# First cross attention of a decoder: scores by 64-row halves, the weight sums a phase earlier, the weight rounding five passes earlier

## The chip, the cores and the metric

One Trainium2 chip, all 8 cores. Every core runs the same program on its own share of the data and there is no exchange between cores. The time is the device time of the slowest core, in microseconds (us). An engine is named as in the profile: PE is TensorE's matmul, PEld its weight load, DVE is VectorE, ACT is ScalarE, POOL is GpSimd, SP is SyncE.

## The reference, cut to what matters

Two decoder layers run one after the other on x (2 x 2048 x 512), each with an attention, a cross attention and a feed forward. The part that is changed is the cross attention of the first layer and what is prepared in it for the feed forward behind it:

```
Q = proj(query, Wq); K = proj(key, Wk); V = proj(value, Wv)      # 16 heads of 32, 77 keys
scores = einsum('bhqd,bhkd->bhqk', Q, K) / sqrt(32)
scores = where(mask == 0, NEG_INF, scores); scores = where(causal, NEG_INF, scores)
out = einsum('bhqk,bhkd->bhqd', softmax(scores), V) @ Wo
...
def weight_quant(w):                      # of the feed forward, for w1 and w2
    scale = 1.0 / clip(mean(abs(w)), 1e-05)
    return clip(round(w * scale), -1.0, 1.0) / scale
```

## The kernel before, in words

The program is a row of phases (attention 0, cross attention 0, feed forward 0, attention 1, the rest), each closed by a barrier of all engines. A phase walks over 16 tiles of 128 rows (TB = 16). On each engine `run_stages` writes the order out: in pass i it calls the listed stages in the order of the list, each with tile i minus its lag. So an engine runs its instructions in the order of that list, in every pass, and waits at each for the semaphores it names. "Pass" below is that i.

Cross attention 0 (`l0_cross_attention`) in pass i: POOL moves tile i (L465), DVE adds it to x, takes the statistics and normalises (L496 to L509). PE turns the normalised tile (L696) and projects the queries of tile i-2 (L717). The scores of tile i-2 come in four groups j of four heads. For each group a matmul of the identity with the mask (L732) starts the bank, and one float32 matmul (L733) of all 128 rows adds the scores of four heads: the keys lie block-diagonal in `x0.keys`, 4 x 77 columns for each j. The groups use two banks in turn, so groups 2 and 3 wait until the exponentials of 0 and 1 have read theirs. DVE takes the maxima of a group (`tops`, L525), ACT its four exponentials with their sums (L643). DVE divides eight heads at a time (L534, L536), PE turns the probabilities (L744), ACT copies them (L663), PE mixes the values (L757), and PE multiplies by Wo (L707) after ACT and DVE have split the mix in a high and a low part (L670, L545).

Beside that the phase prepares the feed forward. Its weights w1 and w2, eight chunks of 128 x 2048, are loaded by SP during attention 0 (L174). ACT sums the absolute values of two chunks at the end of each of the passes 0 to 3 (`weight_sums`, L678). MEAN_AT is 5: in pass 4 DVE adds these sums up (L557), in pass 5 PE spreads them over the partitions (L779, in the bank of the out projection) and DVE makes the means and their inverses (L560 to L563). From pass 7 to 14 DVE rounds one chunk a pass (`round_weights`, L572 and L574), behind the maxima of groups 0 and 1, and POOL makes integers of it (L481). From pass 10 on, for the first eight tiles (EARLY), DVE also takes new statistics (L579, L587), and from pass 12 to 19 it normalises and quantises a tile for the feed forward (L593 to L617), in the same place of its list, with roots on POOL (L397) and integers on ACT (L684).

Attention 0 (`l0_attention`) in pass i: DVE takes statistics and normalises tile i (L223 to L229), PE turns tile i-1 (L331) and multiplies tile i-2 with three weights (L346); ACT casts the turned tile (`high_x`, L288), then squares and copies the products of tile i-2 (L296, L299, L302).

Of the kernel before, what the change touches and what calls it, by code (L numbers as in the profile page):

```python
# [12 lines left out]
P = 128  # L13
# [4 lines left out]
D = 512  # L18
# [9 lines left out]
CONTEXT_AT = 5  # L28
F = 4 * D
# [60 lines left out]
def l0_attention(nc, d, x, own, store, q_hat, gf, x0, ffn, ffn_raw, ffn_in, ident, ones, minus_half, consts):  # L90


    with ExitStack() as ctx:
# [180 lines left out]
        def _(act):  # L274
# [29 lines left out]
            def context(t, p):  # L304

                if t == CONTEXT_AT:
                    act.wait_ge(k_psum, 1)
                    act.wait_ge(keys_zero, 1)
                    for g in range(HC):
                        r = slice(g * DK, (g + 1) * DK)  # L310
                        nc.scalar.activation(x0.keys[r, :, g * K:(g + 1) * K],
                                             psG[r, 0:DC * K].rearrange("p (j k) -> p j k", j=DC),
                                             ACT.Copy, scale=float(DK) ** -0.5).then_inc(k_kept, 1)
# [8 lines left out]
            run_stages(act, [(1, high_x), (0, high_weights), (2, square_sums), (2, context)])  # L322
# [51 lines left out]
class Context:  # L374


    def __init__(self, ph):
        self.keys = ph.sb("keys", [P, DC, HC * K])
        self.values = ph.sb("values", [K, H, DK])
        self.bias = ph.sb("bias", [P, 2, K], BF16)  # L380
# [19 lines left out]
def l0_cross_attention(nc, d, x, q_hat, gf, x0, ffn, ident, identb, ones, minus_half, eps, consts):  # L400


    with ExitStack() as ctx:
# [10 lines left out]
        rstd = ph.sb("rstd", [P, 2])  # L414
        probs = ph.sb("probs", [P, 2, H, K])
# [6 lines left out]
        sums = ph.sb("sums", [P, 2, 4])  # L422
# [31 lines left out]

        flat = "p c t -> p (c t)"
        MEAN_AT = FFN_CHUNKS // 2 + 1

        AHEAD = 10

        @block.gpsimd  # L460
        def _(pool):
# [14 lines left out]
            def integers_of_weights(t, p):  # L476

                u = t - MEAN_AT - 1
                if 0 <= u < FFN_CHUNKS:
                    pool.wait_ge(scaled, u + 1)  # L480
                    nc.gpsimd.tensor_scalar(ffn.ternary(u), ffn.raw(u), -ROUND, 1.0, ALU.add, ALU.mult).then_inc(w_ready, 1)  # L481
# [7 lines left out]
            run_stages(pool, [(0, move), (0, layernorm_scale), (1, integers_of_weights), (AHEAD + 1, early(roots))])  # L489

        @block.vector
        def _(dve):
# [60 lines left out]
            def weight_means(t, p):  # L553

                if t == MEAN_AT - 1:
                    dve.wait_ge(summed, FFN_CHUNKS)
                    nc.vector.tensor_reduce(sum1[:], sums[:], AX_X, ALU.add).then_inc(sum_ready, 1)  # L557
                if t == MEAN_AT:
                    dve.wait_ge(sum_psum, 1)
                    nc.vector.tensor_scalar(mean[:], psW, 1.0 / (D * F), 1e-5, ALU.mult, ALU.max).then_inc(mean_ready, 1)  # L560
                    dve.wait_ge(mean_ready, 1)
                    nc.vector.reciprocal(w_inv[:], mean[:]).then_inc(w_inv_ready, 1)
                    nc.vector.tensor_scalar(ffn.unit[:], mean[:], 1.0 / 127.0, None, ALU.mult).then_inc(unit_ready, 1)  # L563

            def round_weights(t, p):

                u = t - MEAN_AT - 1
                if 0 <= u < FFN_CHUNKS:
                    n, part = u // 4, ffn.raw(u)
                    if u == 0:  # L570
                        dve.wait_ge(w_inv_ready, 1)
                    nc.vector.tensor_scalar(part, part, w_inv[:, n:n + 1], 1.0, ALU.mult, ALU.min).then_inc(clipped, 1)  # L572
                    dve.wait_ge(clipped, u + 1)
                    nc.vector.tensor_scalar(part, part, -1.0, ROUND, ALU.max, ALU.add).then_inc(scaled, 1)  # L574
# [27 lines left out]
            def quantise(t, p):  # L602
# [7 lines left out]
                if t == 0:  # L610
# [9 lines left out]
            run_stages(dve, [(1, low_xn), (2, tops([0, 1])), (0, weight_means), (1, round_weights),  # L620
                             (AHEAD, early(new_statistics)), (AHEAD + 2, early(new_normalise)),
                             (AHEAD, early(new_mean_and_variance)), (AHEAD + 2, early(peak)),
                             (AHEAD + 2, early(quantise)), (4, residual), (0, statistics),
# [3 lines left out]
        def _(act):  # L627
            def keep_qT(t, p):

                reached(act, qT_psum, t)  # L630
                freed(act, scores, t, DC, DC)
# [40 lines left out]
            def weight_sums(t, p):  # L672

                for u in range(2 * t, min(2 * t + 2, FFN_CHUNKS)):
                    act.wait_ge(ffn.arrived[u // 4], 64)
                    if u:
                        act.wait_ge(summed, u)
                    nc.scalar.activation(ffn.ternary(0), ffn.raw(u), ACT.Abs,  # L678
                                         accum_out=sums[:, u // 4, u % 4:u % 4 + 1]).then_inc(summed, 1)

# [2060 lines left out]
```

## Time and profile before

| what | us |
|---|---|
| median of 3 runs (lowest 1111.94, highest 1169.98) | 1112.24 |
| the profiled execution | 1109.29 |
| its span on the slowest core (core 6; the others 1100.5 to 1107.3) | 1107.5 |
| attention 0, 0 to 167.67 | 167.67 |
| cross attention 0, 167.67 to 402.51 | 234.84 |
| feed forward 0, 402.51 to 577.50 | 174.99 |
| attention 1, 577.50 to 940.00 | 362.50 |
| the rest, to 1107.50 | 167.50 |

The first three lines are for the whole program; the five below are stretches of the span, cut where the first instruction of a phase starts. Busy times overlap, so they don't add up to the span; a busy PE is one with a matmul under way, not one at its peak.

### The profile page before, as it was taken

The page shows a single profiled execution, that of the slowest core. Times are in us where ns is not written, and L with a number is a line of the kernel's source. Part 1 is how long each engine was busy: PE and PEld are TensorE (multiplying, and loading weights), DVE is VectorE, ACT ScalarE, POOL GpSimd, SP SyncE. Part 2 cuts the span into 40 slices and gives each one's busy share as a digit, 9 for nine tenths or more (in the row PEclk, how much of TensorE's full clock was granted, in tenths as well). Part 3 has the DMA queues.
Part 4 walks back from the last instruction along what each step waited for, and adds up shares of the span by engine and source line. Part 5 has one row for each costly group of instructions (what it writes and reads, how often), then busy time and mean ns, then how long its engine had stood idle before and what let it go on. Part 6 is the DMA issues. An engine that isn't in the chain of part 4 may idle for free. (4 is left out here: it accounts for less than half of the span.)

```text
span 1107.5 us, 25000 instructions; the slowest of 8 cores (1100.5 to 1107.5 us)
## 1 busy us (share of the span) xinstructions
PE 976.1 (88%) x9707; PEld 656.5 (59%) x9707; DVE 760.2 (69%) x1565; ACT 649.0 (59%) x1422; POOL 364.7 (33%) x635
## 2 busy tenths in 40 slices
PE   3999985899988957988868999999999985999996
PEld 1454434666655623444437868777778764577885
DVE  4435425679999736798936888888888883556553
ACT  3334327877656727997956666766656632327663
POOL 2433432113334306688741022232232132342000
PEclk9999997999999978998998999999999996899999
DMA  8500900000000032000001000010000000614550
GB/s 263 161 2 4 301 0 1 1 2 2 1 2 2 2 112 89 1 1 1 1 17 68 2 2 3 2 40 3 2 2 3 2 2 5 212 39 145 187 167 36
DMA packets 13454, 52.24 MB, mean 47 GB/s; under 512 B 2635, under 2 KB 2891, under 8 KB 10008
## 3 DMA queue, kind: packets, MB, share of 16 engines
q1 hardware_dynamic: 12904, 47.49, 13.2%
q10 hardware_dynamic: 432, 3.15, 1.0%
q8 instruction: 78, 1.28, 0.5%
q14 instruction: 40, 0.33, 0.1%
HBM read 49.58 MB, written 1.05 MB: 46 GB/s over the span
## 5 line engine op out<-in xcount | busy, mean ns | idle before, releaser
L643 ACT ACTIVATE x_probs<-x_banks,x_ntop 128x77 f32<-128x77 f32 x256 | 79.2, 336 | 21.3 <-DVE x_ntop L525 21.3
L1115 PE MATMUL f_banks<-store_store,f_qhT 128*128 128x512 bf16 x256 | 59.5, 387 | 2.3 <-DVE all_x L1026 1.5
L1105 PE MATMUL f_banks<-store_first,f_qxT 128*128 128x512 bf16 x128 | 41.4, 407 | 22.6 <-ACT f_qxT L1041 22.6
L2255 DVE TENSOR_TENSOR store_store<-store_store 128x1024 bf16<-128x1024 f32 x30 | 37.2, 1240 | 27.9 <-ACT store_store L2333 27.8
L643 ACT ACTIVATION_READ_ACCUMULATOR x_probs<-x_banks,x_ntop 128x1 f32 x256 | 55.3, 216 | 0.0
L990 DVE SCALAR_TENSOR_TENSOR f_hid<-f_banks,store_scale,f_b 128x512 f32<-128x512 f32 x64 | 45.4, 746 | 13.3 <-DMA f_b<-in_b_f 8.5
L1850 PE MATMUL a_banks<-a_xh,store_wh 128*128 128x128 bf16 x512 | 50.5, 222 | 3.2 <-ACT a_v L1684 1.8
L2585 PE MATMUL l_banks<-all_x,store_store 128*128 128x256 bf16 x384 | 48.4, 277 | 4.2 <-DVE all_x L2311 3.2
L1850 PE MATMUL a_banks<-a_xl,store_wh 128*128 128x128 bf16 x512 | 50.2, 221 | 0.0
L1850 PE MATMUL a_banks<-a_xh,store_wl 128*128 128x128 bf16 x512 | 50.2, 221 | 0.0
L346 PE MATMUL a_banks<-a_wh,a_xh 128*128 128x512 bf16 x192 | 50.2, 384 | 0.0
L346 PE MATMUL a_banks<-a_wh,a_xl 128*128 128x512 bf16 x192 | 50.2, 384 | 0.0
L346 PE MATMUL a_banks<-a_wl,a_xh 128*128 128x512 bf16 x192 | 50.0, 383 | 0.0
L997 DVE TENSOR_REDUCE f_ah<-f_hid 128x1 f32<-128x2048 f32 x16 | 36.6, 2285 | 16.1 <-ACT f_hid L1053 15.8
L663 ACT COPY x_pT<-x_banks 77x512 f32<-77x512 f32 x64 | 35.0, 586 | 20.4 <-PE x_banks L744 20.4
L471 POOL TENSOR_TENSOR x_var_eps<-x_mv,all_eps 128x1 f32<-128x1 f32 x16 | 3.1, 191 | 132.6 <-DVE x_mv L503 132.6
L1115 PEld LDWEIGHTS f_banks<-store_store,f_qhT 128*128 128x128 bf16 x256 | 25.3, 99 | 33.6 <-issue 3.2
L235 DVE TENSOR_SCALAR l_q_hat<-a_banks,a_rnorm 128x512 f32<-128x512 f32 x16 | 12.0, 750 | 48.2 <-POOL a_rnorm L206 48.2
L1053 ACT ACTIVATE f_hid<-f_hid 128x2048 f32<-128x2048 f32 x16 | 30.6, 1910 | 23.0 <-DVE f_hid L990 23.0
L733 PE MATMUL x_banks<-l_keys,x_qT 128*128 128x308 f32 x128 | 43.9, 430 | 0.0
L2585 PEld LDWEIGHTS l_banks<-all_x,store_store 128*128 128x128 bf16 x384 | 37.7, 99 | 10.2 <-DVE all_x L2311 4.0
L744 PE MATMUL x_banks<-all_ident,x_probs 128*77 128x128 f32 x256 | 38.3, 282 | 4.6 <-DVE x_probs L536 4.6
(416 smaller groups left out, 2927.3 us busy)
## 6 DMA issues: line engine op xcount, KB each, us to landing
store_store<-in_w_f SPq DMA_DIRECT2D x32, 512.0 KB, 4.2
store_store<-in_w_f SPq DMA_DIRECT2D x8, 1024.0 KB, 17.4
all_x<-in_x SPq DMA_DIRECT2D x16, 256.0 KB, 3.2
store_store<-in_w_x SPq DMA_DIRECT2D x4, 1024.0 KB, 9.0
store_store<-in_w_a ACTq DMA_DIRECT2D x3, 1024.0 KB, 12.2
store_store<-in_w_x0q SPq DMA_DIRECT2D x1, 1024.0 KB, 8.2
store_store<-in_w_x0k SPq DMA_DIRECT2D x1, 1024.0 KB, 11.2
store_store<-in_w_x0v SPq DMA_DIRECT2D x1, 1024.0 KB, 12.9
```

The costliest lines, as they stand in the source:

```text
L346: mm = nc.tensor.matmul(bank, s[:, p, c, :], half[:, j, c, :], start=n + c == 0, stop=n == 2 and c == DC - 1)
L643: e = nc.scalar.activation(probs[:, p, h], psS(j)[:, n], ACT.Exp, bias=ntop[:, p, h:h + 1], accum_out=total[:, p, h:h + 1])
L663: nc.scalar.copy(pT[:, g % 2].rearrange("k n t -> k (n t)"), psP(g)).then_inc(pT_ready, 1)
L733: nc.tensor.matmul(psS(j), qT[:, p, j, :], x0.keys[:, j].rearrange("p (n k) -> p n k", n=HC), start=False, stop=True).then_inc(scores, 1)
L744: mm = nc.tensor.transpose(psP(g)[:, n * P:(n + 1) * P], probs[:, p, g * HC + n, :], ident[:])
L990: nc.vector.scalar_tensor_tensor(out=hid[:, p, cols], in0=psH(n), scalar=ffn.scale[:, t:t + 1], in1=b1[:, cols], op0=ALU.mult, op1=ALU.add ...
L997: nc.vector.tensor_reduce(ah[:, p, 0:1], hid[:, p], AX_X, ALU.max, apply_absolute_value=True).then_inc(toph_ready, 1)
L1105: mm = nc.tensor.matmul(psH(n), qxT[:, p, c, :], ffn.up(c)[:, n * D:(n + 1) * D], start=c == 0, stop=c == DC - 1)
L1115: mm = nc.tensor.matmul(psY, qhT[:, p, c, :], ffn.down(c), start=c == 0, stop=c == FC - 1)
L1850: mm = nc.tensor.matmul(bank[:, j * P:(j + 1) * P], w[:, weight, c, j * P:(j + 1) * P], s[:, p, c, :], start=n + c == 0, stop=n == 2 and c ...
L2255: nc.vector.tensor_tensor(wl[:, r].rearrange("p w c t -> p (w c t)"), raw[:, r], wh[:, r].rearrange("p w c t -> p (w c t)"), ALU.subtract) ...
L2585: mm = nc.tensor.matmul(psE(j), w[:, r, 1, j], s[:, g % 2], start=f == 0 and n == 0, stop=f == FC - 1 and n == 2, skip_group_check=True)
```

## The change: what it does

In cross attention 0 the scores of a tile come in two halves q in place of four groups. A half fills both banks: bank r holds the scores of the heads whose keys lie in rows 64r to 64r+63 of the two chunks 2q and 2q+1. Each is a float32 matmul of 64 rows with 154 columns (two heads), so four of them, two rows of the array in turn, make a half. The mask is brought in by a matmul of one row of ones (`ones16`, set by POOL) for each bank; for tile 0, which has the causal mask, by the identity as before. There is one semaphore count for each half: a half waits until all exponentials that read the banks before it are done, and the maxima of both of its banks wait for the whole half. The head order in the probabilities changes with it, and the values and the rows of Wo are taken in that order.

The sums of the weights move from ACT in passes 0 to 3 of cross attention 0 to ACT in attention 0, two chunks behind each of the last four tiles (SUMS_AT = 12). Their total, the matmul that spreads it and the means are made in passes 0 and 1 of cross attention 0, and the rounding of chunk u (DVE) and its integers (POOL) in pass u+2, so in passes 2 to 9 in place of 7 to 14. The new statistics and the quantisation of the tiles keep their passes.

```diff
+SUMS_AT = TB - 4
...
+            def weight_sums(t, p):
+
+                for u in range(2 * (t - SUMS_AT), 2 * (t - SUMS_AT) + 2) if t >= SUMS_AT else ():
+                    act.wait_ge(ffn_in[u // 4], 64)
+                    if u:
+                        act.wait_ge(x0.summed, u)
+                    nc.scalar.activation(ffn.ternary(1), ffn.raw(u), ACT.Abs,
+                                         accum_out=x0.sums[:, u // 4, u % 4:u % 4 + 1]).then_inc(x0.summed, 1)
+
-            run_stages(act, [(1, high_x), (0, high_weights), (2, square_sums), (2, context)])
+            run_stages(act, [(1, high_x), (0, high_weights), (2, square_sums), (2, context), (2, weight_sums)])
...
-            run_stages(pool, [(0, move), (0, layernorm_scale), (1, integers_of_weights), (AHEAD + 1, early(roots))])
+            nc.gpsimd.memset(ones16[:], 1.0).then_inc(ones_made, 1)
+            run_stages(pool, [(0, move), (0, layernorm_scale), (2, chunk(integers_of_weights)), (AHEAD + 1, early(roots))])
...
-                        reached(dve, scores, t, j + 1, DC)
+                        reached(dve, scores, t, j // 2 + 1, 2)
...
-            run_stages(dve, [(1, low_xn), (2, tops([0, 1])), (0, weight_means), (1, round_weights),
+            run_stages(dve, [(1, low_xn), (2, tops([0, 1])), (0, once(weight_sum)), (1, once(weight_means)),
+                             (2, chunk(round_weights)),
...
+                    if q == 0:
                         reached(pe, qT_ready, t)
-                    for j in chunks:
-                        if j < 2:
-                            freed(pe, exp_ready, t, j + 3, DC, back=1)
+                        freed(pe, exp_ready, t, DC, DC, back=1)
...
+                    else:
+                        reached(pe, exp_ready, t, 2, DC)
+                    for r, rows in enumerate(pairs):
+                        if t == 0:
+                            nc.tensor.matmul(psS(r), identb[:], x0.bias[:, 0].unsqueeze(1).to_broadcast([P, HC, K]),
+                                             start=True, stop=False)
                         else:
-                            reached(pe, exp_ready, t, j - 1, DC)
-                        mask = x0.bias[:, 0 if t == 0 else 1].unsqueeze(1).to_broadcast([P, HC, K])
-                        nc.tensor.matmul(psS(j), identb[:], mask, start=True, stop=False)
-                        nc.tensor.matmul(psS(j), qT[:, p, j, :], x0.keys[:, j].rearrange("p (n k) -> p n k", n=HC),
-                                         start=False, stop=True).then_inc(scores, 1)
+                            one = slice(rows.start, rows.start + 1)
+                            nc.tensor.matmul(psS(r), ones16[one], x0.bias[one, 1].unsqueeze(1).to_broadcast([1, HC, K]),
+                                             start=True, stop=False)
+                    for c in range(2):
+                        for r, rows in enumerate(pairs):
+                            mm = nc.tensor.matmul(psS(r)[:, 2 * c:2 * c + 2], qT[rows, p, 2 * q + c],
+                                                  x0.keys[rows, 2 * q + c].rearrange("p (n k) -> p n k", n=2),
+                                                  start=False, stop=c == 1)
+                    mm.then_inc(scores, 1)
```

What stands in a row on three engines, before and now. On DVE in pass 12 of cross attention 0, before, from the maxima of groups 0 and 1 (L525) on; `store_store` is the raw weight, `x_new_xn` the tile that is quantised:

```order
303 L525 TENSOR_REDUCE x_ntop<-x_banks 128x4 x2
304 L572 TENSOR_SCALAR store_store<-store_store,x_w_inv 128x2048
305 L574 TENSOR_SCALAR store_store<-store_store 128x2048
306 L579 BN_STATS x_new_stats<-all_x 128x6
307 L593 TENSOR_SCALAR x_new_xn<-all_x,x_new_mv,x_new_rs 128x512
```

The same pass on DVE in the changed kernel:

```order
309 L547 TENSOR_REDUCE x_ntop<-x_banks 128x4 x2
310 L600 BN_STATS x_new_stats<-all_x 128x6
311 L614 TENSOR_SCALAR x_new_xn<-all_x,x_new_mv,x_new_rs 128x512
312 L63 COPY all_carried<-all_minus_half 128x1
313 L608 BN_AGGR x_new_mv<-x_new_stats 128x2
```

The two rounding instructions have left the pass. They now stand in pass 2, on DVE of the changed kernel, behind the first maxima of all:

```order
139 L538 TENSOR_TENSOR x_xl<-x_banks,x_xh 128x512
140 L547 TENSOR_REDUCE x_ntop<-x_banks 128x4 x2
141 L593 TENSOR_SCALAR store_store<-store_store,x_w_inv 128x2048
142 L595 TENSOR_SCALAR store_store<-store_store 128x2048
143 L518 TENSOR_TENSOR all_x<-all_x,x_moved 128x512
```

so from pass 2 to 9 the addition of the next tile stands behind a rounding. On ACT at the end of attention 0, tiles 12 and 13, before:

```order
60 L299 ACTIVATE a_squares,a_ss<-a_banks 128x512
61 L302 COPY store_first<-a_banks 128x512
62 L288 CAST a_xh<-a_banks 128x512
63 L296 ACTIVATE a_squares,a_ss<-a_banks 128x512
64 L299 ACTIVATE a_squares,a_ss<-a_banks 128x512
65 L302 COPY store_first<-a_banks 128x512
66 L288 CAST a_xh<-a_banks 128x512
```

and now:

```order
60 L300 ACTIVATE a_squares,a_ss<-a_banks 128x512
61 L303 COPY store_first<-a_banks 128x512
62 L329 ACTIVATE store_first,l_sums<-store_store 128x2048 x2
63 L289 CAST a_xh<-a_banks 128x512
64 L297 ACTIVATE a_squares,a_ss<-a_banks 128x512
65 L300 ACTIVATE a_squares,a_ss<-a_banks 128x512
66 L303 COPY store_first<-a_banks 128x512
67 L329 ACTIVATE store_first,l_sums<-store_store 128x2048 x2
68 L289 CAST a_xh<-a_banks 128x512
```

Two sums stand between the copy of a tile and the cast of the next but one, four times. On PE in a pass of cross attention 0, the first scores of a tile, before:

```order
228 L744 MATMUL x_banks<-all_ident,x_probs 77x128 x8
229 L732 MATMUL x_banks<-l_bias,all_identb 128x308
230 L733 MATMUL x_banks<-l_keys,x_qT 128x308
231 L732 MATMUL x_banks<-l_bias,all_identb 128x308
232 L733 MATMUL x_banks<-l_keys,x_qT 128x308
233 L707 MATMUL x_banks<-l_wh,x_ah 128x512 x4
```

and now:

```order
221 L768 MATMUL x_banks<-all_ident,x_probs 77x128 x8
222 L751 MATMUL x_banks<-l_bias,x_ones 128x308 x2
223 L755 MATMUL x_banks<-l_keys,x_qT 128x154 x4
224 L721 MATMUL x_banks<-l_wh,x_ah 128x512 x4
225 L721 MATMUL x_banks<-l_wh,x_al 128x512 x4
```

The place in the row is the same; two masks and two matmuls of 308 columns became two masks and four of 154.

## Rows read from the trace of the kernel before

**Rows 1.** The page's first part: busy time, share of the span, instructions.

```profile
PE 976.1 (88%) x9707; PEld 656.5 (59%) x9707; DVE 760.2 (69%) x1565; ACT 649.0 (59%) x1422; POOL 364.7 (33%) x635
```

**Rows 2.** Passes 2 to 16: stretch, length, busy PE, PEld, DVE, ACT, POOL, PE clock.

```profile
182.78:194.20 11.42, 7.12 (x74) 5.46 (x72) 6.46 (x17) 10.62 (x40) 1.98 (x3) 1.00 0.00 0
194.20:207.14 12.94, 9.97 (x112) 7.18 (x111) 7.24 (x18) 12.55 (x44) 1.99 (x3) 0.91 0.01 1
...
232.47:244.25 11.78, 11.78 (x126) 8.28 (x125) 8.43 (x18) 8.80 (x40) 1.98 (x3) 1.00 0.01 1
...
257.10:269.63 12.53, 12.01 (x126) 8.28 (x125) 12.18 (x21) 8.91 (x39) 4.01 (x4) 1.00 0.00 1
...
282.15:295.53 13.38, 12.22 (x126) 8.31 (x125) 12.98 (x24) 8.81 (x39) 4.01 (x4) 1.00 0.01 1
...
308.12:323.18 15.06, 13.43 (x125) 9.67 (x124) 14.39 (x30) 9.15 (x40) 6.49 (x11) 0.89 0.01 2
...
338.36:353.27 14.91, 12.48 (x126) 8.24 (x125) 14.31 (x30) 9.23 (x40) 6.34 (x11) 1.00 0.01 2
353.27:364.81 11.54, 11.54 (x125) 8.12 (x124) 10.41 (x28) 8.92 (x40) 5.17 (x13) 1.00 0.01 2
364.81:376.17 11.36, 11.36 (x122) 7.86 (x121) 8.00 (x22) 8.91 (x40) 2.69 (x9) 1.00 0.01 2
```

**Rows 3.** Timeline of pass 9: rounding on DVE, integers and the move on POOL (start, us).

```profile
270.46 1.28 DVE L572 TENSOR_SCALAR store_store<-store_store,x_w_inv 128x2048 f32<-128x2048 f32 x1
271.77 1.23 DVE L574 TENSOR_SCALAR store_store<-store_store 128x2048 f32<-128x2048 f32 x1
...
276.13 1.90 POOL L481 TENSOR_SCALAR store_store<-store_store 128x2048 bf16<-128x2048 f32 x1
276.25 2.06 DVE L509 TENSOR_SCALAR x_xn<-all_x,x_mv,x_rstd 128x512 f32<-128x512 f32 x1
...
278.45 1.63 DVE L536 TENSOR_TENSOR x_probs<-x_probs,x_inv 128x616 f32<-128x616 f32 x1
```

**Rows 4.** Timeline of pass 6, without a rounding: the same two DVE instructions.

```profile
239.31 1.17 DVE L509 TENSOR_SCALAR x_xn<-all_x,x_mv,x_rstd 128x512 f32<-128x512 f32 x1
...
240.63 0.80 DVE L536 TENSOR_TENSOR x_probs<-x_probs,x_inv 128x616 f32<-128x616 f32 x1
```

**Rows 5.** Timeline of pass 6, PE: score groups 2 and 3 of a tile.

```profile
237.41 0.30 PE L732 MATMUL x_banks<-l_bias,all_identb 128*128 128x308 bf16 x1
...
237.55 0.68 PE L733 MATMUL x_banks<-l_keys,x_qT 128*128 128x308 f32 x2
...
238.06 0.30 PE L732 MATMUL x_banks<-l_bias,all_identb 128*128 128x308 bf16 x1
```

**Rows 6.** Timeline of attention 1, PE: 16 matmuls on 64 x 64 quarters, next group.

```profile
607.92 1.10 PE L1887 MATMUL a_banks<-store_store,a_qT 64*64 64x128 f32 x32
608.95 0.66 PE L1747 MATMUL a_banks<-all_ident,a_skq 128*128 128x128 f32 x4
```

**Rows 7.** Timeline of pass 2 and 3: a weight sum on ACT, and PE behind it.

```profile
190.60 1.91 ACT L678 ACTIVATE store_first<-store_store 128x2048 bf16<-128x2048 f32 x1
...
193.13 0.31 PE L732 MATMUL x_banks<-l_bias,all_identb 128*128 128x308 bf16 x1 [2.40 <-ACT x_qT L632]
```

**Rows 8.** Timeline of attention 0: cast of tile 14, normalisation and turn of tile 15.

```profile
136.58 0.59 ACT L288 CAST a_xh<-a_banks 128x512 bf16<-128x512 f32 x1
...
140.20 0.55 DVE L229 TENSOR_SCALAR a_xn<-all_x,a_mv,a_rstd 128x512 f32<-128x512 f32 x1 [1.26 <-POOL a_rstd L195]
...
144.10 0.60 PE L331 MATMUL a_banks<-all_ident,a_xn 128*128 128x128 f32 x4
```

**Rows 9.** The end of attention 0: last copy on ACT, last instruction on DVE.

```profile
160.28 0.59 ACT L302 COPY store_first<-a_banks 128x512 f32<-128x512 f32 x1 [1.90 <-PE a_banks L346]
...
166.03 0.69 DVE L271 TENSOR_SCALAR l_gf<-a_banks 128x512 f32<-128x512 f32 x1 [4.38 <-PE a_banks L371]
```

**Rows 10.** DMA busy tenths in 40 slices of the stretch 105 to 160 us.

```profile
DMA  0001999999999999999999500000000000000000
```

More of the change, by code:

```diff
@@ L377, in __init__ @@
     def __init__(self, ph):
-        self.keys = ph.sb("keys", [P, DC, HC * K])
+        self.keys = ph.sb("keys", [P, DC, 2 * K])
         self.values = ph.sb("values", [K, H, DK])
+        self.sums = ph.sb("sums", [P, 2, 4])
+        self.summed = ph.sem("summed")
         self.bias = ph.sb("bias", [P, 2, K], BF16)
@@ L551, in residual, with weight_sum, weight_means, round_weights @@
                 nc.vector.tensor_tensor(x[:, t], psY, x[:, t], ALU.add).then_inc(x_added, 1)
[L553 to L574, printed above, removed]
+            def weight_sum():
+                dve.wait_ge(x0.summed, FFN_CHUNKS)
+                nc.vector.tensor_reduce(sum1[:], x0.sums[:], AX_X, ALU.add).then_inc(sum_ready, 1)
+            def weight_means():
+                dve.wait_ge(sum_psum, 1)
+                nc.vector.tensor_scalar(mean[:], psW, 1.0 / (D * F), 1e-5, ALU.mult, ALU.max).then_inc(mean_ready, 1)
+                dve.wait_ge(mean_ready, 1)
+                nc.vector.reciprocal(w_inv[:], mean[:]).then_inc(w_inv_ready, 1)
+                nc.vector.tensor_scalar(ffn.unit[:], mean[:], 1.0 / 127.0, None, ALU.mult).then_inc(unit_ready, 1)
+            def round_weights(u):
+                n, part = u // 4, ffn.raw(u)
+                if u == 0:
+                    dve.wait_ge(w_inv_ready, 1)
+                nc.vector.tensor_scalar(part, part, w_inv[:, n:n + 1], 1.0, ALU.mult, ALU.min).then_inc(clipped, 1)
+                dve.wait_ge(clipped, u + 1)
+                nc.vector.tensor_scalar(part, part, -1.0, ROUND, ALU.max, ALU.add).then_inc(scaled, 1)
             def new_statistics(t, p):
@@ L670, in high_a @@
                 nc.scalar.copy(ah[:, p].rearrange(flat), psV).then_inc(ah_ready, 1)
[L672 to L679, printed above, removed]
             def integers(t, p):
@@ L686, in _ @@
             run_stages(act, [(2, keep_qT), (1, high_xn), (3, keep_pT([0, 1])), (2, exponentials([0, 1])),
-                             (AHEAD + 2, early(integers)), (3, keep_pT([2, 3])), (2, exponentials([2, 3])), (3, high_a), (0, weight_sums)])
+                             (AHEAD + 2, early(integers)), (3, keep_pT([2, 3])), (2, exponentials([2, 3])),
+                             (3, high_a)])
         @block.tensor
@@ L756, in mix @@
                 for n in range(HC):
[L757 removed]
+                    mm = nc.tensor.matmul(psV[n * DK:(n + 1) * DK, g * P:(g + 1) * P], x0.values[:, head(g, n)],
                                           pT[:, g % 2, n, :], start=True, stop=True)
@@ L772, in mix_last, with weight_sum @@
                 mix(3, t, p).then_inc(attnT_psum, 1)
-            def weight_sum(t, p):
-                if t == MEAN_AT:
-                    pe.wait_ge(sum_ready, 1)
-                    pe.wait_ge(x_added, MEAN_AT - 4)
-                    nc.tensor.matmul(psW, ones[:], sum1[:], start=True, stop=True).then_inc(sum_psum, 1)
-            run_stages(pe, [(0, weight_sum), (2, queries), (1, turn_xn), (3, turn_first), (2, score([0, 1])),
-                            (4, out_projection), (3, mix_first), (2, score([2, 3])), (3, mix_last)])
+            def weight_sum():
+                pe.wait_ge(sum_ready, 1)
+                nc.tensor.matmul(psW, ones[:], sum1[:], start=True, stop=True).then_inc(sum_psum, 1)
+            run_stages(pe, [(0, once(weight_sum)), (2, queries), (1, turn_xn), (3, turn_first), (2, score(0)),
+                            (4, out_projection), (3, mix_first), (2, score(1)), (3, mix_last)])
 class FfnWeights:
@@ L2721, in layouts @@
             i["L1_ffn_w2"][experts].reshape(UNITS, P, D)], 2),
-        **{f"w_x0{n}": lin(i[f"L0_xattn_W{n}"]) for n in "qkvo"},
+        **{f"w_x0{n}": lin(i[f"L0_xattn_W{n}"]) for n in "qkv"},
+        "w_x0o": lin(i["L0_xattn_Wo"].reshape(2, 2, 2, 2, DK, D).transpose(0, 2, 1, 3, 4, 5).reshape(D, D)),
     }
```

42 lines of the change are left out of this document (23 added, 19 removed).

## The prediction

> **What bounds the kernel now.** The page's first part names PE, busy for 88% of the span [rows 1], but that is a mean over five phases, and the change lies in two of them. So the second view is the timeline of cross attention 0, cut at the first maxima of each pass, where a rounding stands or doesn't [rows 2]. The reader is to see three kinds of pass there.
>
> In pass 6 PE is busy for all of 11.78 us, and no other engine for more than 8.80: PE bounds it. Passes 15 and 16, with quantisation and no rounding, are of that kind too (11.54 and 11.36, PE busy throughout). In pass 8, with a rounding, DVE is busy for 12.18 of 12.53 us and PE waits for it: DVE bounds it. In passes 12 to 14 a rounding and a quantisation meet, DVE is busy for 14.39 of 15.06 and 14.31 of 14.91, and PE is left idle for 1.6 to 2.4 us of each. Pass 2 is a fourth kind: ACT is busy for 10.62 of 11.42 us, two of its instructions are sums of weights of 1.91 each, and PE sits idle for 2.40 until ACT has come to the queries [rows 7]; pass 3 is alike (ACT 12.55 of 12.94).
>
> What a rounding costs DVE is more than its two instructions of 1.28 and 1.23 (2.46 from start to end). While POOL makes the integers (1.90), the normalisation takes 2.06, and the next move of POOL then meets the division, which takes 1.63 [rows 3]. Without a rounding the same two take 1.17 and 0.80 [rows 4]. So a rounding costs DVE 2.46 + 0.89 + 0.83 = 4.2 us, and a pass of pass 6's kind has 11.78 - 8.43 = 3.35 us to spare for it. A pass that has a quantisation as well has none.
>
> **The change part by part.** *Rounding in passes 2 to 9.* The work stays the same, eight times 4.2 us on DVE, in the same order on DVE and on POOL behind the same maxima. Passes 4 to 9 then all are of pass 8's kind: 6 x 12.53 = 75.2 us, where the same passes took 282.15 - 207.14 = 75.0. No gain there: the roundings stand where PE, ACT's sums and the making of the means had filled the time already. The means themselves now stand in pass 1, in which PE works at the first queries; I cost them at nothing.
>
> Passes 2 and 3 took 207.14 - 182.78 = 24.4. Now ACT has lost two sums in each and DVE has got 4.2 us more. If DVE is dense there, they are passes of 12.53 less the work that DVE hasn't got yet (8.43 - 6.46 and 8.43 - 7.24): 21.9. If they cost as much as full ones: 25.1. In pass 2 the division waits for exponentials of the very first tile, so DVE isn't dense; I take the middle, 23.5.
>
> Passes 10 and 11 (308.12 - 282.15 = 26.0 us) lose the rounding and keep the new statistics. Passes 12 to 14 (353.27 - 308.12 = 45.2) lose it and keep the quantisation: on DVE 14.91 - 4.2 = 10.7 each. Both then come down to what PE allows, and that depends on the halves.
>
> *Scores by halves.* Two groups now take PE 2 x 0.65 = 1.30 us (from one mask to the next, 237.41 to 238.06), 0.14 for a mask and 0.51 for two records of 308 columns [rows 5]. A half has the same columns: 2 masks, and 4 matmuls of two records of 154. If the two row halves of the array don't overlap, it takes the same 1.30; if they do fully, 0.14 + 0.51 = 0.65. The nearest row is in attention 1: 16 float32 matmuls on quarters of the array, 32 records of 128 columns, take 608.95 - 607.92 = 1.03 us [rows 6]. One after the other, at 0.51 us for 616 columns, they would take 3.4, four abreast 0.85. So quarters do run abreast, and 0.18 is lost around them. I take 0.65 + 0.18 = 0.83, some 0.85 us a half: 0.45 saved twice a pass. PE's 11.78 becomes 10.9.
>
> A rule speaks against that. In the Trainium skill, TensorEngine Tiling (Array Packing), Key Properties, it says that a change of the tiling mode, not just of the tile, drains TensorE; no price is given there. The skill's TensorE: Matmul & The Clock Gate, Single matmul latency, puts the fixed part of one matmul at about 166 ns, and by it my estimate is 0.5 us for the three changes of a half (whole array, one row, 64 rows, whole array) and a half of 1.15 us, which would bring the sum to about 1099 us. The 0.18 of the quarters [rows 6], with a change to the whole array behind them, is lower; the row decides until a run shows the half itself.
>
> So passes 10 and 11 take 2 x 10.9 = 21.8. In 12 to 14 DVE has 10.7 and PE 10.9, and two engines that are both full don't meet exactly: pass 15 had 10.41 on DVE and took 11.54, 0.24 less than pass 6. I take 11.3, so 33.9. Passes 15 and 16 (376.17 - 353.27 = 22.9) have PE as their bound and DVE at 10.41 and 8.00: 11.1 + 10.9 = 22.0. The last half behind them saves 0.4. The coarser waits (a half needs all exponentials of the tile before it; both maxima wait for the whole half) cost nothing as long as ACT's 8.80 us fit in the pass.
>
> *Sums in attention 0.* Four pairs, some 4.0 us each (two of 1.91 and their reading), behind the copies of tiles 12 to 15. Their data must be there: the DMA engines are busy until the 23rd of 40 slices of 1.375 us, which ends at 136.6 [rows 10], and the first pair starts at 136.6, with the half that was loaded first. No wait. Behind the pair stands the cast of tile 14, at 136.58 now; from its start to the end of the normalisation of tile 15 there are 140.75 - 136.58 = 4.2 us, and PE turns that tile at 144.10 [rows 8]. With the pair ahead: 140.6 + 4.2 = 144.8, and a release: PE waits 1.0. It can be nothing, or all 4.0. The second pair delays only the cast of tile 15, needed a whole tile later, the third no cast at all. The last pair follows the copy at 160.28 and ends near 166.0, while DVE works until 166.72 [rows 9]: hidden. With the memset of the ones on POOL: +1.2.
>
> The sum: (23.5 - 24.4) + (75.2 - 75.0) + (21.8 - 26.0) + (33.9 - 45.2) + (22.0 - 22.9) - 0.4 + 1.2 = -16.3 us. The profiled execution took 1109.29 us (span 1107.5); it becomes 1093.0. The median of the runs, 1112.24, is 2.95 above it, so I forecast **1096 us**.
>
> **The rivals.** *The halves bring nothing.* They take 1.30 or a little more, since what overlaps is lost in the mode changes. Passes at PE's bound stay at 11.78: 10 and 11 cost 1.8 more than forecast, 12 to 14 1.4, 15, 16 and the last half 1.3. That gives 1100.5. For it speaks that the masks of one row were never run here; against it, the quarters that run abreast [rows 6].
>
> *The roundings cost more where they are now.* They meet other work in the early passes, as in pass 10, the rounding with the new statistics, which took 13.38 [rows 2]. At 13.4 in place of 12.53, eight passes cost 7 more: 1103. Against it: the list and POOL's order are the same as in pass 8.
>
> *The collisions with POOL go.* If PE's shorter pass shifts POOL so that the integers and the move no longer meet the normalisation and the division, a rounding pass loses 0.89 + 0.83 and ends at PE's 10.9: eight times 1.6 less, 1083. Against it: the integers start 0.12 us ahead of the normalisation because both wait for the same root on POOL, and that stays so.
>
> *Slower: the small matmuls run one by one.* A float32 matmul takes 0.68 us from its start to its end [rows 5]. If each of the four, and each mask at 0.30, has to finish before the next starts, a half takes 3.3 us, PE's pass 15.8, and 15 passes take 237 in place of 193: 1156. It turns the result from a half of 1.8 us on, when PE's pass reaches 12.8 and fifteen of them outweigh all that is saved. Against it: the quarters take 0.03 us a record [rows 6].
>
> **How the numbers follow.** Forecast 0.62, with a range of its own of 1090 to 1101 (passes 2 and 3 at 21.9 to 25.1, a half at 0.65 to 1.0, which is the 0.18 lost twice, passes 12 to 14 at 10.9 to 11.8, attention 0 at 0 to 4). Halves that bring nothing 0.20, dearer roundings 0.09, collisions gone 0.06, slower 0.03. The range of 1089 to 1105 leaves out the last two, the upper end of the dearer roundings and the tail of the forecast. About 2% is what a measurement of this kernel tells from no change, so faster begins below 1090.0: the collisions, and a small part of the forecast, 0.09. Slower, above 1134.5, is the last rival: 0.03. Within: 0.88.
>
> **What would show it.** Passes 2 to 9 at about 12.5 with DVE full, 10 to 16 at about 11 with PE full, the longest pass no longer 12 to 14. A half of about 0.85 us from its first mask to what follows it. No wait of PE for the queries' copy in passes 2 and 3. In attention 0 one late turn, of tile 15. I am wrong if a half takes over 1.3, if passes 4 to 9 come out far from 12.5 (then DVE's place among its neighbours matters more than its work), or if ACT waits for the weights in attention 0.

## The result, and the profile after

The changed kernel takes 1098.74 us (median of 4 runs, 1097.0 to 1099.31) beside 1112.45 for the kernel before on the same chip: a ratio of 0.9884, 95% interval 0.9872 to 0.9897, or 13.7 us less where 16.3 were forecast. Cross attention 0 is 14.5 us shorter (233.2 to 218.7, medians of the cores) and starts 0.65 later, which is the result to 0.2 us. The profiled execution took 1097.0 us. Medians below can include disturbed runs; the ratios leave those out, so ratios are compared.

The page's first part, of the changed kernel: PE has lost 9.1 us of busy time and keeps its share, so it says as little of the change as [rows 1] did.

```profile
PE 967.0 (88%) x9835; PEld 651.4 (59%) x9835; DVE 762.1 (70%) x1565; ACT 648.2 (59%) x1422; POOL 364.4 (33%) x636
```

The passes of cross attention 0, cut as in [rows 2] (stretch, length, busy PE, PEld, DVE, ACT, POOL, PE's granted clock, then DMA's share and GB/s):

```profile
182.18:194.27 12.09, 8.09 (x84) 6.83 (x88) 11.11 (x17) 7.27 (x36) 4.04 (x4) 0.86 0.00 0
194.27:206.25 11.98, 9.01 (x121) 6.83 (x120) 11.60 (x18) 8.57 (x39) 4.02 (x4) 1.00 0.01 3
...
256.56:269.14 12.58, 11.45 (x133) 7.92 (x132) 12.30 (x19) 8.81 (x39) 4.02 (x4) 1.00 0.00 1
...
281.72:292.93 11.21, 11.21 (x133) 7.91 (x132) 9.01 (x21) 8.68 (x39) 1.98 (x3) 1.00 0.01 1
292.93:304.72 11.79, 11.62 (x135) 8.02 (x134) 9.32 (x21) 8.67 (x39) 4.42 (x9) 1.00 0.01 2
...
316.19:327.66 11.47, 11.42 (x133) 7.84 (x132) 10.34 (x28) 9.09 (x41) 4.60 (x10) 1.00 0.00 1
...
350.61:361.46 10.85, 10.85 (x129) 7.40 (x128) 7.81 (x21) 8.89 (x40) 2.69 (x9) 1.00 0.01 2
```

Passes 4 to 9 are DVE's (12.30 of 12.58 us), and pass 10 has PE busy from end to end. The long passes 12 to 14 are gone: 11.47 where 15.06 and 14.91 stood. Behind the last pass the clock falls, and the last output projection but one runs at half speed there (1.89 us for four matmuls that take 1.04 at 361.35):

```profile
371.83 1.89 PE L721 MATMUL x_banks<-l_wh,x_ah 128*128 128x512 bf16 x4 [1.84 <-DVE x_al L567]
```

```profile
372.00:376.00 4.00, 4.00 (x10) 1.36 (x9) 2.02 (x7) 0.63 (x1) 0.00 (x0) 0.50 0.00 0
```

Pass 7 shows why a rounding pass is DVE's. These are rows of its timeline; a bracket is the idle time of the engine ahead of a row and what ended it:

```profile
250.44 1.90 POOL L502 TENSOR_SCALAR store_store<-store_store 128x2048 bf16<-128x2048 f32 x1
250.50 2.12 DVE L531 TENSOR_SCALAR x_xn<-all_x,x_mv,x_rstd 128x512 f32<-128x512 f32 x1
...
252.30 1.44 POOL L488 TENSOR_TENSOR x_moved<-l_q_hat,l_gf 128x512 f32<-128x512 f32 x1
...
252.75 1.64 DVE L558 TENSOR_TENSOR x_probs<-x_probs,x_inv 128x616 f32<-128x616 f32 x1
...
254.45 1.10 PE L768 MATMUL x_banks<-all_ident,x_probs 128*77 128x128 f32 x8 [1.12 <-DVE x_probs L558]
```

The collisions of [rows 3] have moved along with the roundings, and PE pays for them with 1.12 us at the turn of the divided weights.

On PE, a half in pass 10 with the turn ahead of it and the projection behind:

```profile
290.88 1.04 PE L768 MATMUL x_banks<-all_ident,x_probs 128*77 128x128 f32 x8
291.85 0.31 PE L751 MATMUL x_banks<-l_bias,x_ones 1*128 1x308 bf16 x2
292.08 0.80 PE L755 MATMUL x_banks<-l_keys,x_qT 64*128 64x154 f32 x8
292.81 0.61 PE L721 MATMUL x_banks<-l_wh,x_ah 128*128 128x512 bf16 x2
```

From the first mask to the projection it is 0.96 us, and the turn ahead of it takes 0.97 from start to start.

In attention 0, PE waits 0.34 us for tile 15 before it can turn it, and the last instruction of DVE, 165.92 in place of 166.03 [rows 9], is not later:

```profile
143.21 0.66 PE L341 MATMUL a_banks<-all_ident,a_xn 128*128 128x128 f32 x4 [0.34 <-DVE a_xn L230]
...
165.92 0.69 DVE L272 TENSOR_SCALAR l_gf<-a_banks 128x512 f32<-128x512 f32 x1 [5.11 <-PE a_banks L381]
```

### The profile page after: what moved, and what is told of

Read it like the earlier page. It is cut to its first block and busy times, and to the rows that moved or that the text cites. A ratio compares the mean times of both kernels' runs of the same rounds, so it can differ in the third digit from the quotient of the medians.

```text
span 1095.2 us, 25271 instructions; the slowest of 8 cores (1086.3 to 1095.2 us)
## 1 busy us (share of the span) xinstructions
PE 967.0 (88%) x9835; PEld 651.4 (59%) x9835; DVE 762.1 (70%) x1565; ACT 648.2 (59%) x1422; POOL 364.4 (33%) x636
## 5 line engine op out<-in xcount | busy, mean ns | idle before, releaser
L1012 DVE SCALAR_TENSOR_TENSOR f_hid<-f_banks,store_scale,f_b 128x512 f32<-128x512 f32 x64 | 45.3, 745 | 15.9 <-DMA f_b<-in_b_f 11.2
L1075 ACT ACTIVATE f_hid<-f_hid 128x2048 f32<-128x2048 f32 x16 | 30.6, 1910 | 25.1 <-DVE f_hid L1012 25.1
L1559 DVE TENSOR_TENSOR store_memory<-a_banks,store_memory 32x132 f32<-32x132 f32 x128 | 36.8, 288 | 6.7 <-PE a_banks L1852 3.6
```

The costliest lines, as they stand in the source:

```text
L1012: nc.vector.scalar_tensor_tensor(out=hid[:, p, cols], in0=psH(n), scalar=ffn.scale[:, t:t + 1], in1=b1[:, cols], op0=ALU.mult, op1=ALU.add ...
L1559: nc.vector.tensor_tensor(block, psM[r, :, g], block, ALU.add).then_inc(m_ready, 1)
```

## The experiments

Beside the time, each run has a sharper measure: the length of cross attention 0, from POOL's first move to the first memset of feed forward 0, as the median of the eight cores. What follows it varies by 4 to 8 us from core to core in every run, and that blurs the total.

| kernel | ratio to before, 95% | cross attention 0, us |
|---|---|---|
| before | 1 | 233.2 |
| changed | 0.9884 (0.9872 to 0.9897) | 218.7 |
| changed again (c1) | 0.9849 (0.9836 to 0.9861) | 218.8 |
| 1: changed, late roundings | 0.9946 (0.9933 to 0.9958) | 228.3 |
| 2: changed, full groups | 0.9882 (0.9863 to 0.9901) | 219.8 |
| 3: before, halves | 1.0011 (0.9997 to 1.0024) | 235.8 |
| 4: integers on ACT | 0.9851 (0.9837 to 0.9866) | 219.2 |
| 5: POOL's integers later | 0.9784 (0.9772 to 0.9797) | 209.4 |
| 6: integers on ACT, elsewhere | 0.9787 (0.9775 to 0.9800) | 210.6 |
| 7: rows in turn | 0.9862 (0.9841 to 0.9882) | 219.3 |
| 8: 5 with full groups | 0.9801 (0.9783 to 0.9820) | 212.2 |
| 9: 5 with late roundings | 0.9903 (0.9888 to 0.9919) | 223.4 |
| 10: before, integers later | 0.9940 (0.9925 to 0.9955) | 228.2 |
| 11: 5, PE kept busy | 0.9753 (0.9735 to 0.9771) | 206.4 |

Theory A: the gain is the roundings' leaving the passes that quantise too. Theory B: it is the halves. The first three runs undo or isolate the parts.

**1. Roundings late again.**

```diff
-(2, chunk(integers_of_weights))   # POOL
+(7, chunk(integers_of_weights))
-(2, chunk(round_weights))         # DVE
+(7, chunk(round_weights))
```

> The changed kernel with its roundings and integers of weights put back to passes 7 to 14, where they stood before; sums in attention 0 and scores by halves stay. Theory A (the gain is the roundings' leaving the passes that have a quantisation too): passes 12 to 14 at 14.5 to 15.0 us again (+3.4 each), 10 and 11 at 13 (+1.6 each), and passes 2 to 6 down to about 11.3 (-1.2 each): +7, some 1106 us. Theory B (the gain is the halves, which spare PE 0.66 us in each of 15 passes): within 2 us of the changed kernel's 1098.7.

Measured: 1106.29 us; cross attention 0 grew by 9.6. Theory A holds, theory B falls. Passes 4 to 6 came out at 11.20, 10 and 11 at 13.44 and 12.61, and 12 to 14 longer than expected. So in the changed kernel the roundings cost 4.0 us in passes 4 to 9 (75.5 against 71.5) and give back 15.5 in 10 to 14 (57.4 against 72.9).

Passes 12 to 14:

```profile
303.96:319.38 15.42, 12.95 (x131) 9.46 (x132) 14.42 (x30) 9.21 (x40) 6.73 (x11) 0.89 0.01 2
319.38:335.73 16.35, 13.99 (x131) 10.30 (x132) 14.47 (x29) 9.21 (x40) 6.64 (x11) 0.79 0.00 1
335.73:350.80 15.07, 12.70 (x131) 9.03 (x132) 14.38 (x29) 9.21 (x40) 5.72 (x10) 0.89 0.01 2
```

DVE's work in the middle one is that of the kernel before in the same pass, and the clock isn't:

```profile
323.18:338.36 15.18, 12.75 (x127) 8.44 (x126) 14.40 (x30) 9.29 (x41) 6.20 (x11) 1.00 0.00 1
```

In the waits of PE in that pass (what waited for what: us in total, times, longest) before has

```profile
PE x_banks L757 <- ACT x_pT L663: 1.6, 1, 1.6
```

and run 1

```profile
PE x_banks L781 <- ACT x_pT L685: 2.2, 1, 2.2
```

In this pair PE's work ahead of the wait is shorter, the wait is longer, and behind it the granted clock fell. The length of the wait alone doesn't settle that: one pass earlier, at 315.85, the kernel before has a wait of the same 1.6 us, and behind that its clock fell:

```profile
315.85 0.91 PE L757 MATMUL x_banks<-x_pT,l_values 77*32 77x128 f32 x16 [1.57 <-ACT x_pT L663]
```

```profile
318.00:320.00 2.00, 2.00 (x21) 2.00 (x20) 2.00 (x2) 2.00 (x14) 2.00 (x2) 0.50 0.00 0
```

**2. Full groups in the changed kernel**, and **3. halves alone in the kernel before.** The core of the edit, in 3 as shown and in 2 the other way round:

```diff
-nc.tensor.matmul(psS(j), qT[:, p, j, :], x0.keys[:, j]..., start=False, stop=True)
+for c in range(2):
+    for r, rows in enumerate(pairs):
+        nc.tensor.matmul(psS(r)[:, 2 * c:2 * c + 2], qT[rows, p, 2 * q + c], x0.keys[rows, 2 * q + c]..., ...)
```

> The changed kernel with the scores of attention in four groups of 128 rows again, as before; roundings in passes 2 to 9 and sums in attention 0 stay. Theory A: only the passes that PE bounds, 10 to 16, get longer, by 0.4 to 0.65 each: +3 to +4.5, some 1102 to 1103 us; passes 4 to 9 stay at 12.5 to 12.6. Theory B: all 15 passes get longer by 0.66: +10, some 1108 us.

> The kernel before with the halves alone; sums, means and roundings where they stood. Theory A: passes 5, 6, 15 and 16, which PE bounds, lose 0.5 to 0.66 each, those with a rounding nothing: -2 to -3, some 1110 us; passes 12 to 14 stay near 15. Theory B: -8 to -10, some 1103 us.

Measured: 2 gave 1101.08 us, and a ratio that can't be told from the changed kernel's; cross attention 0 grew by 1.1. Passes 12 to 15 took 11.78 in place of 11.47, pass 10 11.57 in place of 11.21, while 4 to 9 stayed at 12.52. Theory A's places are right and its sum is too high: passes 10 to 16 got 2.1 longer, and what lies behind them 0.7 to 2.4 shorter on seven cores (25.0 in the changed kernel, 24.34 or 22.65 here; on the cores with 22.65 the clock stayed at 1.00). 3 gave 1113.21 us, no gain at all, where -2 to -3 was expected; cross attention 0 grew by 2.6: passes 4 and 6 got shorter (11.43, 11.21), but 12 to 14 came out at 15.42, 16.41 and 15.09 with the clock at 0.89, 0.79 and 0.89, as in run 1. Theory B falls here too.

Before, run 3, run 1 and the changed kernel differ by one part each, and cross attention 0 goes from 233.2 to 235.8, 228.3 and 218.7. In that order the halves cost 2.6 us, the sums in attention 0 (with the means) give 7.5, and the earlier roundings 9.6. The cores of run 1 lie between 224.5 and 229.7, so these parts are good to some 2 us. Theory A names the largest part, not the whole. The order matters: taken away last, in run 2, the halves are worth 1.1.

What a half saves is read from run 2, the first scores of a tile with their neighbours:

```profile
293.50 1.04 PE L758 MATMUL x_banks<-all_ident,x_probs 128*77 128x128 f32 x8
294.37 0.30 PE L746 MATMUL x_banks<-l_bias,all_identb 128*128 128x308 bf16 x1
294.51 0.68 PE L747 MATMUL x_banks<-l_keys,x_qT 128*128 128x308 f32 x2
295.03 0.30 PE L746 MATMUL x_banks<-l_bias,all_identb 128*128 128x308 bf16 x1
295.17 0.68 PE L747 MATMUL x_banks<-l_keys,x_qT 128*128 128x308 f32 x2
295.68 0.59 PE L721 MATMUL x_banks<-l_wh,x_ah 128*128 128x512 bf16 x2
```

Two groups take 1.31 us, a half 0.96. But the turn ahead, 0.87 here, takes 0.97 ahead of a half, so the half costs 1.06. Both halves of a tile together bring PE's own pass from 11.78 to 11.20, 0.29 for each.

**4. The integers on ACT.**

```diff
-nc.gpsimd.tensor_scalar(ffn.ternary(u), ffn.raw(u), -ROUND, 1.0, ALU.add, ALU.mult)   # POOL
+nc.scalar.activation(ffn.ternary(u), ffn.raw(u), ACT.Copy, bias=-ROUND)   # ACT, last of its pass
```

> The changed kernel with the integers of weights made by ACT, behind its copy of the attention's output, in place of POOL. Theory A (a rounding pass is DVE's, and 1.6 us of it are the normalisation and the division slowed down while POOL works): normalisation 1.2 or less in place of 2.1 us, first division 0.8 in place of 1.64, passes 2 to 9 at 11.2 to 11.5 in place of 12.58: -8 to -10, some 1089 to 1091 us. Rival (ACT's 1.9 us stand ahead of the copy of the queries and PE waits for them, or the collision is with something else than POOL's integers): passes stay at 12.3 to 13, some 1097 to 1102 us.

Measured: 1095.23 us, cross attention 0 at 219.2, passes 4 to 9 at 12.53. The collisions with the integers were gone (division 0.80; normalisation 1.48, since it still meets the move: in pass 11 of the changed kernel, without the move beside it, it takes 0.54), and the rival took their place. ACT's integers stand ahead of the queries' copy, and PE waits for that:

```profile
253.87 1.97 ACT L697 ACTIVATE store_store<-store_store 128x2048 bf16<-128x2048 f32 x1
255.68 0.63 ACT L649 COPY x_qT<-x_banks 128x512 f32<-128x512 f32 x1
...
256.36 0.31 PE L751 MATMUL x_banks<-l_bias,x_ones 1*128 1x308 bf16 x2 [1.26 <-ACT x_qT L649]
```

**5. POOL's integers put off**, and **6. ACT's integers behind the copies.**

```diff
# 5, POOL
 pool.wait_ge(scaled, u + 1)
+reached(pool, probs_ready, u, 2, 2)
-[(0, move), (0, layernorm_scale), (2, chunk(integers_of_weights)), ...
+[(0, move), (3, chunk(integers_of_weights)), (0, layernorm_scale), ...
# 6, ACT, the function of 4
+[(2, keep_qT), (1, high_xn), (3, chunk(integers_of_weights)), (3, keep_pT([0, 1])), ...
```

> The changed kernel with POOL's integers of weights put off: they stand behind the next tile's move and wait for the second division of the same pass. The move then meets the normalisation (1.48 us in the run with the integers on ACT) and no work of POOL meets the divisions (0.80 each). Theory A (the collisions make a rounding pass DVE's): DVE's busy time in passes 4 to 9 falls from 12.30 to about 10.9, the passes from 12.58 to 11.3 to 11.7, cross attention 0 from 218.7 to some 211: 1090 to 1092 us. Rival (the integers now meet the maxima, the next rounding's two instructions or the copies of DVE, which get as much longer): passes stay at 12.3 to 13, 1097 to 1101 us.

> The changed kernel with the integers on ACT, one pass later than the rounding and behind the copies of the queries and of the normalised rows, in place of ahead of them. Theory A (in the run with them ahead ACT's 1.97 us took the collisions' place, because the queries' copy waited for them): PE waits no longer for the queries' copy, ACT's copies of the turned weights and its first exponentials come 1 to 1.3 us later, which PE has room for: passes 4 to 9 at 11.4 to 11.9, 1091 to 1094 us. Rival (ACT's chain from the first maxima to the second scores has no room): 12.3 to 12.8, 1097 to 1100 us.

Measured: 1088.03 and 1088.43 us, 209.4 and 210.6 in cross attention 0, passes 4 to 9 at 11.20 in both. Theory A holds, and 4 had only exchanged one bound for another. A rounding pass of run 5 and its timeline:

```profile
252.01:263.22 11.21, 11.21 (x133) 7.90 (x132) 10.83 (x20) 8.66 (x39) 3.88 (x5) 1.00 0.01 1
```

```profile
258.46 1.27 POOL L488 TENSOR_TENSOR x_moved<-l_q_hat,l_gf 128x512 f32<-128x512 f32 x1
258.53 1.49 DVE L532 TENSOR_SCALAR x_xn<-all_x,x_mv,x_rstd 128x512 f32<-128x512 f32 x1
...
260.17 0.80 DVE L559 TENSOR_TENSOR x_probs<-x_probs,x_inv 128x616 f32<-128x616 f32 x1
...
262.07 1.90 POOL L503 TENSOR_SCALAR store_store<-store_store 128x2048 bf16<-128x2048 f32 x1 [2.33 <-DVE x_probs L559]
```

DVE's work fell from 12.30 to 10.83, PE is busy throughout, and the integers now lie beside DVE's reads of PSUM, which kept their 0.68 and 0.86.

**7. The four matmuls of a half in another order**, and the changed kernel again.

```diff
-for c in range(2):
-    for r, rows in enumerate(pairs):
+for r, rows in enumerate(pairs):
+    for c in range(2):
```

> The changed kernel with the four matmuls of a half in another order: both of the upper 64 rows, then both of the lower, in place of in turn. If matmuls on the two row halves overlap when they alternate (0.73 us for eight records of 154 columns, where two records of 308 took 0.51 and eight of 154 one after the other would take 1.02), the half grows from 0.96 to about 1.2, PE's passes 10 to 16 by 0.5 each, cross attention 0 from 218.7 to about 222, 1102 us. If they don't overlap in either order, the half stays at 0.96 and the time within 1 us of the changed kernel's.

> The changed kernel once more, beside these runs on the same chip, so that differences of a few us can be told: 1098 to 1100 us, cross attention 0 at 218 to 220 us on most cores.

Measured: 219.3 and 218.8 in cross attention 0, a half of 0.97 us in run 7 (287.59 to 288.56). The order of the four doesn't matter, so alternation isn't what makes eight records of 154 columns take 0.73; what does was not found. Run c1's ratio is 0.0035 below the changed kernel's first, with 218.8 for 218.7 in cross attention 0: differences of 0.3% between ratios taken at different times aren't the kernel's. The ratios of runs 4 and 7, near that of c1, are no gain over the changed kernel.

**8. Run 5 with full groups; 9. run 5 with late roundings; 10. the kernel before with the integers put off.** 8 takes the edit of run 2, 9 that of run 1 (with the wait on the tile of that pass), 10 is

```diff
 pool.wait_ge(scaled, u + 1)
+reached(pool, probs_ready, u + 5, 2, 2)
-[(0, move), (0, layernorm_scale), (1, integers_of_weights), ...
+[(0, move), (2, integers_of_weights), (0, layernorm_scale), ...
```

> The version with POOL's integers put off, with the scores in four groups of 128 rows again. Theory (the halves spare PE 0.58 us a pass, 11.78 to 11.20, and it shows only where PE is the bound): passes 4 to 9, which took 12.5 with either form while DVE bounded them, are PE's now and get 0.57 longer, 11.78; cross attention 0 from 209.4 to 215 to 216, 1093 to 1095 us. Rival (the halves are worth nothing, as in the two comparisons so far): 209 to 211, 1087 to 1090 us.

> The version with POOL's integers put off, with the roundings back in passes 7 to 14. Theory (it still matters which passes have the rounding, since one with a quantisation has no room on DVE for its 2.46 us, collisions or not): passes 7 to 9 stay at 11.2, 12 to 14 go from 11.47 to 13.0 to 13.6, cross attention 0 to 214 to 217, 1093 to 1096 us. Rival (the collisions alone made the late roundings dear): 12 to 14 at 11.5 to 12, 1087 to 1090 us.

> The kernel before with POOL's integers put off in the same manner and nothing else: behind the next move, waiting for the second division of the pass. Theory: passes 7 to 9 from 12.5 to 11.8, which PE's four groups take, 10 from 13.4 to 12.2, 12 to 14 from 15.05 to 13.4 to 13.9: cross attention 0 from 233.2 to some 225, 1103 to 1105 us. Rival (in this kernel another chain binds): 231 to 233, 1109 to 1112 us.

Measured: 1090.41, 1101.48 and 1114.98 us (by the ratios, run 10 gains 0.6%). In 8 the passes are as the theory has them,

```profile
250.50:262.29 11.79, 11.74 (x125) 8.29 (x125) 10.94 (x20) 8.81 (x40) 3.87 (x5) 1.00 0.01 1
```

0.58 more than in run 5, and yet cross attention 0 grew by 2.8 and not by 6: passes 2 and 3 took 10.28 and 10.69, 3.0 less than in run 5 (run 11 says why). In 9 passes 7 to 9 stayed at 11.2, and 12 to 14 went to 16.89, 16.50 and 15.15, beyond the theory and far from the rival. Pass 12, and PE's wait in it:

```profile
297.09:313.98 16.89, 13.63 (x131) 9.96 (x132) 13.85 (x31) 9.41 (x41) 8.34 (x12) 0.80 0.01 2
```

```profile
PE x_banks L782 <- ACT x_pT L686: 3.2, 1, 3.2
```

So the place of the roundings matters without the first collisions too. How much of that is the 2.46 us of the rounding itself and how much the clock (0.80, 0.79 and 0.89 in the three passes) was not separated. In 10 passes 7 to 9 came to 11.78 as expected, and 12 to 14 only to 14.84, 15.95 and 14.20: 5.0 us in cross attention 0 in place of 8.

**11. PE kept busy.** Run 5's two slow passes, then PE's waits in that stretch, then slices of 2 us:

```profile
183.21:194.21 11.00, 7.87 (x84) 6.84 (x88) 9.63 (x17) 7.15 (x36) 3.52 (x4) 0.84 0.00 0
194.21:207.20 12.99, 11.71 (x121) 9.50 (x120) 10.25 (x19) 8.55 (x39) 4.23 (x5) 0.74 0.01 3
```

```profile
PE x_banks L748 <- ACT x_probs L666: 3.2, 1, 3.2
...
PE x_banks L752 <- ACT x_probs L666: 1.3, 1, 1.3
```

```profile
188.00:190.00 2.00, 2.00 (x21) 2.00 (x20) 1.82 (x5) 1.41 (x9) 1.65 (x3) 0.50 0.00 0
...
198.00:200.00 2.00, 2.00 (x25) 1.27 (x23) 1.90 (x7) 0.60 (x4) 0.64 (x2) 0.50 0.00 0
```

Both waits are those of a second half for all exponentials of the first. Behind each the clock is 0.50, the lower of its two levels, 1.2 GHz. On three of the cores the second slow stretch was shorter, and pass 3 took 11.40.

```diff
+nc.tensor.matmul(psV, x0.wh[:, WO, n % DC, 0:P], x0.wh[:, WO, n % DC], start=True, stop=True)   # 12, 4, 13 and 5 times
```

> The version with POOL's integers put off, and 34 matmuls of 512 columns whose results nobody reads, put on PE where it waits at the start of cross attention 0: 12 behind the sum of the weights, 4 ahead of the first queries, 13 and 5 ahead of the second scores of the first two tiles. In that version the granted clock is 0.50 for 3 to 6 us behind idle times of 5.0, 3.2 and 1.3 us there, and passes 2 and 3 take 24.0 us. Theory (PE's idle time, from the second scores' wait for all exponentials of the first, brings the clock down, and that takes back what the halves save there): the clock stays at 1.00 in pass 3 and nearly so in pass 2, the two take 21.5 to 22.5, cross attention 0 goes from 209.4 to 205 to 208, 1084 to 1087 us. Rival (the clock comes down all the same, or the added matmuls delay what follows as much): passes 2 and 3 at 24 to 26, 1088 to 1091 us.

Measured: a ratio of 0.9753, cross attention 0 at 206.4, and the clock at 1.00:

```profile
183.13:193.63 10.50, 9.31 (x92) 6.40 (x92) 9.52 (x19) 7.16 (x36) 3.04 (x4) 1.00 0.01 2
193.63:204.15 10.52, 9.98 (x124) 7.25 (x125) 10.13 (x18) 8.44 (x39) 3.88 (x5) 1.00 0.01 2
```

The theory holds, the rival falls: 21.0 us for the two passes, less than expected, with 34 matmuls more. It is the fastest version here, some 27 us below the kernel before.

## Why the prediction was right, point by point

**The range and the main mechanism held.** Passes 2 to 16 of the profiled cores were to fall from 193.4 to 176.4 and fell to 179.3. The total by itself confirms only part of that: run 2, without the halves, has the same ratio.

| passes | before | forecast | measured |
|---|---|---|---|
| 2, 3 | 24.4 | 23.5 | 24.07 |
| 4 to 9 | 75.0 | 75.2 | 75.47 |
| 10, 11 | 26.0 | 21.8 | 23.0 |
| 12 to 14 | 45.2 | 33.9 | 34.42 |
| 15, 16 | 22.9 | 22.0 | 22.32 |

Behind pass 16 a saving of 0.4 was forecast. By the medians of the cores that stretch grew from 23.9 to 25.0, with the fall of the clock shown above in it; the kernel before has a milder one there (0.62 from 388 to 392 us on core 0). The forecast's start for passes 2 and 3, 24.4, is that of one core; the median of the cores before is 25.1.

*Roundings.* Right in place, and near in size: passes 10 to 14 came to 57.4 where 55.7 was forecast, and run 1 prices the move at 9.6 us net. Passes 4 to 9 come out as before for the reason given, that the roundings fill what the sums and the means leave: 74.5 in run 3, 71.5 without the sums (run 1), 75.5 with the roundings in (medians). The signs held: no wait of PE for the queries' copy in passes 2 and 3, and no wait of ACT for the weights in attention 0. DVE was not quite full in passes 2 and 3, with 11.11 of 12.09 and 11.60 of 11.98.

*Halves.* The term that was mis-sized: 0.45 saved a half was forecast, 0.29 measured, so PE's pass is 11.20 and not 10.9. I had the tail of the quarters [rows 6] but not the 0.10 that the turn ahead loses. What I had estimated by the Trainium skill (TensorEngine Tiling (Array Packing), Key Properties, and TensorE: Matmul & The Clock Gate, Single matmul latency) was 1.15; the measured 1.06 lies between that and my 0.85. The 0.10 fits a drain at the change of mode, but no run tells a drain from another cause. Pass 11, at 11.79, has a division of 1.76 us beside POOL's move, which I didn't see.

*Coarser waits.* This step failed: I put them at nothing as long as ACT fits in the pass. In passes 2 and 3, where PE has little else to do, they are waits of 3.2 and 1.3 us, in the changed kernel as in run 5 (under 11), where before has 1.5 and 0.4 in pass 2:

```profile
PE x_banks L747 <- ACT x_probs L665: 3.2, 1, 3.2
...
PE x_banks L751 <- ACT x_probs L665: 1.3, 1, 1.3
```

With the clock behind them they cost run 5 some 3 us on the profiled core, 1.4 on three others. In run 3 passes 2 and 3 took 13.01 and 13.37 in place of 11.42 and 12.94, and with the clock in 12 to 14 that uses up all that the halves save.

*Sums in attention 0.* The late turn was forecast at 1.0 us and is 0.34; the first move came at 167.75 for 167.1 (medians), 0.65 late for 1.2. I gave the sums' leaving no gain beyond passes 2 and 3; from run 3 to run 1 it is 7.5 by the medians, 3.9 on the two profiled cores, where passes 2 and 3 give 2.4 and pass 5, which has lost the means, 1.2.

*The rivals.* Halves that bring nothing, at 1100.5, is nearest by the time, and true of the total (run 2), for another reason than mine: the matmuls do get shorter, PE just isn't the bound in passes 2 to 9. The collisions going, at 1083, did not happen in this change; when runs 5 and 6 made it happen, it gave 9 us in cross attention 0 where I had worked out 13, because PE's pass is 11.2 and pass 3 slowed down.

## What to carry to other kernels

Moving DVE work can cost more than the work itself, by what its neighbours then meet on POOL; look at which POOL instruction runs beside which DVE instruction in the new place, and move that one too. A saving on PE is worth its size only in stretches that PE bounds; elsewhere it turns into idle time, and in run 5 filling such idle time brought the clock back and 3 us with it. An engine that has room on average (ACT, 8.8 of 12.6 us) has room only at certain places of its row: the same 1.97 us cost 1.3 a pass at one place and nothing at another.

## What the runs showed of the hardware

Each of DVE's slowed instructions ends a fixed time after the POOL instruction that it met. The normalisation ends 0.28 us behind the integers (252.34, 252.62) and 0.29 behind the move (259.73, 260.02); the longer division ends 0.65 behind the move in pass 7 (253.74, 254.39) and in pass 11 (302.94, 303.59). That fits a wait for the whole of POOL's instruction. The Trainium skill, SBUF — State Buffer, in the section on the two separate sides, says that GpSimd and those DVE instructions that use a 2-port mode or have two SBUF inputs share a port pair by an exclusive lock, and that the one that comes second fully blocks; the rows agree with the blocking.

PE's clock fell behind single waits of 3.2 and 2.2 us, but in run 5 behind one of 1.3 us too, some 10 us after the other, and stayed low for 6 us of full work. The length of one wait doesn't decide it: behind the same 1.57 us the clock fell in pass 12 of before and kept 1.00 in pass 13, a wait of 2.3 us kept 1.00 in run 10 (pass 12), and so did the 1.3 us in pass 3 of the changed kernel. What decides between these was not tried.
